# First token block projected on its own, full projections behind the first scores, second parts on POOL

## The diff under test

The loads of the projection weights are split in two (q, k1, k2 first). Block 0 is transposed, copied and multiplied with the three weights alone into two banks (first_bank), from which q0T and k0T are made. The transposes of blocks 1 to 3 follow, then the first scores, and behind them the full projections and V. The statistics of each block are now taken strictly in turn, and the inverse deviation is made for block 0 first and then for blocks 1 to 3. ScalarE makes the high parts after the first exponentials; VectorE makes the rests after the row maxima of fills 0 and 1; the second parts are made by POOL, each ahead of its own subtraction (ScalarE made them before). The padding of V is zeroed after the deviations. Three of twelve warm-up products go. The filler products of the later ticks write to another bank.

```diff
--- before.py
+++ after.py
@@ -127,7 +127,7 @@
     DOWN_LAG = 2
 
 
-    WARM_UP, KEEP_UP, KEEP_TICK = 12, 2, 2
+    WARM_UP, KEEP_UP, KEEP_TICK = 9, 2, 2
 
 
     EARLY, FLUSH_ROOM = 0, 0
@@ -266,7 +266,7 @@
         ident, identb = sb("ident", [P, P]), sb("identb", [P, P], BF16)
         maskf, maskb = sb("maskf", [P, P]), sb("maskb", [P, 4, P], BF16)
         headsel, qscale = sb("headsel", [P, G, NG]), sb("qscale", [P, G])
-        minus_half, minus_one = sb("minus_half", [P, 2]), sb("minus_one", [P, 1])
+        minus_half, minus_one = sb("minus_half", [P, NJ - 1]), sb("minus_one", [P, 1])
         zeros, warm = sb("zeros", [P, 512], BF16), sb("warm", [P, 1])
         wp = sb("wp", [P, 5 * D + E])
         lam_in, nlam = sb("lam_in", [P, H]), sb("nlam", [P, H])
@@ -309,11 +309,12 @@
         HB = [bank(f"H{i}") for i in range(HRING)]
         xt_banks = [XB] + S[:XT_RING - 1]
         item_banks, late_banks = HB + S[:RING - 1], [OB, S[RING - 1]]
-        proj_bank, n1t_bank = (YB, OB, HB[1]), (HB[0], S[2])
+
+        first_bank, proj_bank, n1t_bank = (HB[1], YB), (YB, OB, XB), (HB[0], S[2])
 
 
         ld_x = [sem(f"ld_x{j}") for j in range(2)]
-        ld_proj, ld_lam, ld_ffn = sem("ld_proj"), sem("ld_lam"), sem("ld_ffn")
+        ld_proj, ld_rest, ld_lam, ld_ffn = sem("ld_proj"), sem("ld_rest"), sem("ld_lam"), sem("ld_ffn")
         ld_down = sem("ld_down")
         consts, pads, mask_ready, lam_exp, qscale_ready = (
             sem("consts"), sem("pads"), sem("mask_ready"), sem("lam_exp"), sem("qscale_ready"))
@@ -323,6 +324,7 @@
         rs = {k: sem(f"rs_{k}") for k in kinds}
         n1_ready, n1t_full, n1t_evac = sem("n1_ready"), sem("n1t_full"), sem("n1t_evac")
         first_q, first_k, high_ready = sem("first_q"), sem("first_k"), sem("high_ready")
+        first_full = [sem(n) for n in ("first_q_full", "first_k_full")]
         proj_full, v_full = sem("proj_full"), sem("v_full")
         rest_ready, second_ready, parts_ready = sem("rest_ready"), sem("second_ready"), sem("parts_ready")
         parts_stored = [sem(f"parts_stored{m}") for m in range(3)]
@@ -380,7 +382,8 @@
                 return x[2 * c * P:2 * (c + 1) * P, :].rearrange("(j p) d -> p j d", p=P)
 
             sp.dma_start(xin[:, 0:2, :], x_pair(0)).then_inc(ld_x[0], 16)
-            sp.dma_start(wp[:, :], wproj).then_inc(ld_proj, 16)
+            sp.dma_start(wp[:, 0:3 * D], wproj[:, 0:3 * D]).then_inc(ld_proj, 16)
+            sp.dma_start(wp[:, 3 * D:], wproj[:, 3 * D:]).then_inc(ld_rest, 16)
 
             def load_up(src, sh, dst):
                 experts = dst[:, 2:, :].rearrange("p (e c) n -> p e (c n)", e=E)
@@ -467,14 +470,15 @@
                 gp.tensor_tensor(rstd[kind][:, b:b + 1], ve[kind][:, b:b + 1], minus_half[:, 0:1],
                                  ALU.pow).then_inc(rs[kind], 1)
 
+            for lo, hi in ((0, 1), (1, NJ)):
+                pool.wait_ge(st["in"], hi)
+                then_wait(gp.tensor_scalar(ve["in"][:, lo:hi], mv["in"][:, lo:hi, 1], 1.0, EPS, ALU.mult, ALU.add))
+                gp.tensor_tensor(rstd["in"][:, lo:hi], ve["in"][:, lo:hi], minus_half[:, 0:hi - lo],
+                                 ALU.pow).then_inc(rs["in"], 1)
             gp.memset(vpad[:, :, :, :], 0.0).then_inc(vpad_zeroed, 1)
-            for c in range(2):
-                pool.wait_ge(st["in"], 2 * (c + 1))
-                then_wait(gp.tensor_scalar(ve["in"][:, 2 * c:2 * (c + 1)], mv["in"][:, 2 * c:2 * (c + 1), 1], 1.0, EPS,
-                                           ALU.mult, ALU.add))
-                gp.tensor_tensor(rstd["in"][:, 2 * c:2 * (c + 1)], ve["in"][:, 2 * c:2 * (c + 1)], minus_half[:, :],
-                                 ALU.pow).then_inc(rs["in"], 1)
             for m in range(3):
+                pool.wait_ge(rest_ready, m + 1)
+                gp.tensor_copy(parts[:, m, 1, :], rest[:, m, :]).then_inc(second_ready, 1)
                 pool.wait_ge(second_ready, m + 1)
                 gp.tensor_tensor(parts[:, m, 2, :], rest[:, m, :], parts[:, m, 1, :],
                                  ALU.subtract).then_inc(parts_ready, 1)
@@ -535,21 +539,14 @@
             nc.scalar.copy(identb[:, :], ident[:, :])
             nc.scalar.copy(maskb[:, :, :], maskf[:, :].unsqueeze(1).broadcast_to([P, 4, P])).then_inc(mask_ready, 1)
 
-            for c in range(2):
-                act.wait_ge(n1t_full, c + 1)
-                nc.scalar.copy(n1T[:, 2 * c * P:2 * (c + 1) * P], n1t_bank[c][:, 0:2 * P]).then_inc(n1t_evac, 1)
-
-            for m in range(3):
-                act.wait_ge(proj_full, m + 1)
-                if m:
-                    nc.scalar.copy(k0T[:, m - 1, :], proj_bank[m][:, 0:P]).then_inc(first_k, 1)
-                nc.scalar.activation(parts[:, m, 0, :], proj_bank[m][:, :], ACT.Copy, scale=SCALE if m == 0 else 1.0
-                                     ).then_inc(high_ready, 1)
+            act.wait_ge(n1t_full, 1)
+            nc.scalar.copy(n1T[:, 0:P], n1t_bank[0][:, 0:P]).then_inc(n1t_evac, 1)
+            act.wait_ge(first_full[1], 1)
+            nc.scalar.copy(k0T[:, :, :].rearrange("p m n -> p (m n)"), first_bank[1][:, 0:2 * P]).then_inc(first_k, 1)
+            act.wait_ge(n1t_full, 2)
+            nc.scalar.copy(n1T[:, P:T], n1t_bank[1][:, 0:T - P]).then_inc(n1t_evac, 1)
             act.wait_ge(ld_lam, 16)
             nc.scalar.activation(lam_in[:, :], lam_in[:, :], ACT.Exp, scale=-1.0).then_inc(lam_exp, 1)
-            for m in range(3):
-                act.wait_ge(rest_ready, m + 1)
-                nc.scalar.copy(parts[:, m, 1, :], rest[:, m, :]).then_inc(second_ready, 1)
 
             for t in range(TICKS):
                 def exponentials(f):
@@ -567,6 +564,12 @@
                     act.wait_ge(abs_ready, abs_before[t - EXR + 1])
                 for f in todo[:1]:
                     exponentials(f)
+
+                if t == 0:
+                    for m in range(3):
+                        act.wait_ge(proj_full, m + 1)
+                        nc.scalar.activation(parts[:, m, 0, :], proj_bank[m][:, :], ACT.Copy,
+                                             scale=SCALE if m == 0 else 1.0).then_inc(high_ready, 1)
 
                 for bi in items_at.get(t - 1, ()):
                     k = number[bi]
@@ -648,23 +651,17 @@
             qscale_mark = note(v.tensor_reduce(qscale[:, :], headsel[:, :, :], AX.X, ALU.add))
             for c in range(2):
                 dve.wait_ge(ld_x[c], 16)
-                pair = (2 * c, 2 * c + 1)
-                marks = [sums("in", xin[:, b, :], b) for b in pair]
-                for b, sums_mark in zip(pair, marks):
-                    variance("in", b, sums_mark)
+                for b in (2 * c, 2 * c + 1):
+                    variance("in", b, sums("in", xin[:, b, :], b))
             for b in range(NJ):
-                dve.wait_ge(rs["in"], b // 2 + 1)
+                dve.wait_ge(rs["in"], 2 if b else 1)
                 normalise(n1[:, b, :], xin[:, b, :], "in", b).then_inc(n1_ready, 1)
 
             after(qscale_mark)
-            for m in range(3):
-                dve.wait_ge(high_ready, m + 1)
-                v.scalar_tensor_tensor(out=rest[:, m, :], in0=proj_bank[m][:, :], scalar=SCALE if m == 0 else 1.0,
-                                       in1=parts[:, m, 0, :], op0=ALU.mult, op1=ALU.subtract).then_inc(rest_ready, 1)
-                if m == 0:
-                    for i in range(G):
-                        v.tensor_scalar(q0T[:, i, :], proj_bank[0][:, 0:P], qscale[:, i:i + 1], None,
-                                        ALU.mult).then_inc(first_q, 1)
+            dve.wait_ge(first_full[0], 1)
+            for i in range(G):
+                v.tensor_scalar(q0T[:, i, :], first_bank[0][:, 0:P], qscale[:, i:i + 1], None,
+                                ALU.mult).then_inc(first_q, 1)
 
             def route(b, k):
 
@@ -710,10 +707,15 @@
             mark = {}
             sab_mark = rz_mark = negc_mark = 0
             row_max(0)
+            row_max(1)
             dve.wait_ge(lam_exp, 1)
             then_wait(v.tensor_scalar(lam_in[:, :], lam_in[:, :], 1.0, None, ALU.add))
             then_wait(v.reciprocal(lam_in[:, :], lam_in[:, :]))
             nlam_mark = note(v.tensor_scalar(nlam[:, :], lam_in[:, :], -1.0, None, ALU.mult))
+            for m in range(3):
+                dve.wait_ge(high_ready, m + 1)
+                v.scalar_tensor_tensor(out=rest[:, m, :], in0=proj_bank[m][:, :], scalar=SCALE if m == 0 else 1.0,
+                                       in1=parts[:, m, 0, :], op0=ALU.mult, op1=ALU.subtract).then_inc(rest_ready, 1)
             for t in range(TICKS):
                 def y_wait(use):
                     dve.wait_ge(y_full, y_number[use] + 1)
@@ -809,7 +811,8 @@
                     row_max(f)
                 short_steps(0)
                 for f in fills_at[t + 1][:1] if t + 1 < HEADS else ():
-                    row_max(f)
+                    if f > 1:
+                        row_max(f)
```

(35 more changed lines are left out.)

## The computation

```python
x = x + layernorm(attn(layernorm(x)))          # differential attention, 16 heads of 8
x = x + layernorm(ffn(layernorm(x)))           # 8 experts, top 2, and a shared one

def attn(x):
    q, k1, k2, v = (split_heads(x @ W.T) for W in (Wq, Wk1, Wk2, Wv))
    a1 = softmax(causal(q @ k1.T * SCALE)); a2 = softmax(causal(q @ k2.T * SCALE))
    a = a1 - sigmoid(lambda_logit) * a2
    a = a / maximum(sum(abs(a)), 1e-6)
    return merge_heads(a @ v) @ Wo.T

def ffn(x):                                    # comb: softmax scores of the top 2 experts
    y = sum(comb[:, e:e+1] * swiglu(x, w1[e], w2[e], w3[e]) for e in range(8))
    return y + swiglu(x, sw1, sw2, sw3)
```

## Baseline

| what | value |
|---|---|
| median of 2 runs | 206.82 us (206.01 to 207.64) |
| the profiled execution's own time | 206.82 us |
| its slowest core, span | 205.2 us |
| spans of the 8 cores | 198.3 to 205.2 us |
| granted TensorE clock, mean of the core | 0.915 |
| busy: TensorE / VectorE / ScalarE / POOL | 85% / 78% / 66% / 50% |
| busy in 10 to 20 us: TensorE / VectorE / ScalarE / POOL | 7.84 / 6.42 / 5.75 / 4.05 us |
| share of the DMA engines, 40 to 60 us | 0.96 |

### One profiled run, no edit

How to read it: one execution, slowest core, us unless ns; L and a number is a source line. 1 busy time by engine, 2 the same in 40 slices (tenths; PEclk the granted TensorE clock), 3 DMA queues, 4 the chain that set the end, 5 groups by cost and what they waited for, 6 DMA issues and landing times.

```text
span 205.2 us, 5450 instructions; the slowest of 8 cores (198.3 to 205.2 us)
## 1 busy us (share of the span) xinstructions
PE 173.5 (85%) x1400; PEld 133.9 (65%) x1400; DVE 159.9 (78%) x447; ACT 134.6 (66%) x444; POOL 103.3 (50%) x199
## 2 busy tenths in 40 slices
PE   6786965898499699899899698899894889999980
PEld 2234433466278398678478486678693789999980
DVE  1457689989877987789889989888996438879762
ACT  4147789987657575999998778998987132232210
POOL 6307000863775467656888888838884102222101
PEclk9979799658757979999999999999999699999999
DMA  4826323799997000000000000000000000000000
GB/s 113 261 70 162 109 82 106 142 282 123 126 231 148 0 5 0 3 3 3 2 2 3 0 0 19 2 3 0 0 3 3 16 0 0 3 2 2 3 13 13
DMA packets 14602, 10.55 MB, mean 51 GB/s; under 512 B 1068, under 2 KB 14444, under 8 KB 14572
## 3 DMA queue, kind: packets, MB, share of 16 engines
q1 hardware_dynamic: 14156, 10.07, 21.5%
q10 hardware_dynamic: 416, 0.14, 0.3%
HBM read 8.76 MB, written 1.44 MB: 50 GB/s over the span
## 4 chain that ended last, share of the span: by engine, by line
PE 43%; issue 19%; DVE 15%; POOL 13%; ACT 6%; DMA 2%; POOLq 1%; DVEq 1%; ACTq 0%
PE H L1018 10%; PE S L1018 5%; DVE nm L708 4%; POOL rz L501 4%; PE OB L1064 4%; ACT ex L560 4%; PE S L930 3%; PE OB L1086 3%; PE XB L1038 3%; PE S L1086 2%; PE S L945 2%; PE S L956 2%; POOL scaled L510 2%; DMA xin<-x 2%; POOL yacc L525 2%
## 5 line engine op out<-in xcount | busy, mean ns | idle before, releaser
L560 ACT ACTIVATE ex<-S,nm 128x128 f32<-128x128 f32 (+3 forms) x128 | 67.2, 538 | 14.0 <-DVE nm L708 13.5
L708 DVE TENSOR_REDUCE nm<-S 128x1 f32<-128x384 f32 (+3 forms) x88 | 54.6, 633 | 8.0 <-PE S L956 7.7
L930 PE MATMUL S<-k_stack,q_stack 72*128 72x256 bf16 (+2 forms) x96 | 30.9, 359 | 10.8 <-ACT ex L560 8.1
L501 POOL TENSOR_TENSOR rz<-Z,minus_one 128x1 f32<-128x1 f32 x48 | 27.6, 574 | 23.8 <-DVE ex L832 15.7
L1018 PE MATMUL H<-n2T,w1s 128*128 128x128 f32 x160 | 27.6, 297 | 3.0 <-DVE gact L853 2.6
L1038 PE MATMUL XB<-ident,ex 128*128 128x128 f32 x148 | 26.3, 296 | 2.2 <-ACT xT L591 2.2
L560 ACT ACTIVATION_READ_ACCUMULATOR ex<-S,nm 128x1 f32 x128 | 27.4, 214 | 0.0
L576 ACT ACTIVATE th<-H 128x256 f32<-128x256 f32 x40 | 15.8, 396 | 17.3 <-PE H L1018 14.6
L591 ACT COPY xT<-XB 128x512 f32<-128x512 f32 (+2 forms) x45 | 23.7, 526 | 5.0 <-PE XB L1038 4.9
L1018 PEld LDWEIGHTS H<-n2T,w1s 128*128 128x128 f32 x160 | 22.3, 202 | 6.6 <-issue 4.8
L832 DVE SCALAR_TENSOR_TENSOR ex<-ex,negc 128x128 f32<-128x128 f32 (+3 forms) x49 | 25.1, 525 | 1.0 <-POOL negc L502 0.4
(11 more groups left out here) (151 smaller groups left out, 287.7 us busy)
## 6 DMA issues: line engine op xcount, KB each, us to landing
k_stack<-k_parts SPq DMA_DIRECT2D x18, 96.0 KB
w1s<-w SPq DMA_DIRECT2D x1, 1408.0 KB, 8.9
w3s<-w SPq DMA_DIRECT2D x1, 1408.0 KB, 9.0
w2s<-w_full SPq DMA_DIRECT2D x1, 1024.0 KB, 9.3
q_stack<-q_parts SPq DMA_DIRECT2D x9, 96.0 KB
k_parts<-parts SPq DMA_DIRECT2D x6, 128.0 KB, 2.3
k_stack<-k_parts SPq DMA_DIRECT2D x12, 48.0 KB
q_parts<-parts SPq DMA_DIRECT2D x3, 128.0 KB, 2.3
```

The lines of the kernel that those rows point to most:

```text
L501: then_wait(gp.tensor_tensor(rz[:, i:i + 1], Z[:, zb, 1, h:h + 1], minus_one[:, :], ALU.pow))
L560: ins = nc.scalar.activation(ex[:, u % EXR, m, 0:N], S[f % RING][:, c * N:(c + 1) * N], ACT.Exp, bias=nm[:, u % NMR, m:m + 1], scale=1.0, ...
L708: v.tensor_reduce(dst, src, AX.X, ALU.max, negate=True).then_inc(nm_ready, 1)
L930: mm(sbank[:, c * N:(c + 1) * N], stacks[0][:, h, j * P:(j + 1) * P], stacks[1 + m][:, h, 0:N], start=(c == 0), stop=False, skip_group_che ...
```

## Timing with the edit

New time over old: 1.0221, so slower.

The kernel after takes 211.45 us (median of 11 runs, 209.74 to 213.17), the kernel before 206.55 us (median of 10, 205.35 to 211.07). The ratio is 1.0221, 95% interval 1.017 to 1.0271: slower by 2.2%, clear of noise, with the line of 2% inside the interval. The profiled execution of after took 212.09 us; its slowest core spans 210.2 us at a mean granted clock of 0.901.

A forecast was written before the change was run, and what follows sets the result against it. The prediction set an early gain of 2.0 to 2.4 us against TensorE's k_stack gate at 55 us, 1.2 to 1.5 later and partly or wholly absorbed; sum -0.5 us, giving 206.3 us, between 203.2 and 209.4.

The forecast's parts named there:

- the early scores: Head of the attention: full projections leave the stretch before the first scores, about 4.8 us earlier, of which 2.0 to 2.4 stays.
- the late stack loads: SyncE's queue: second parts on POOL delay the third parts, so stores, stack loads and w3 shift by 1.2 to 1.5 us.
- The first scores start near 10: TensorE, first block projected on its own: first scores near 10 us instead of 14.88, about 4.8 us earlier.
- The second exponentials at about 17.7 instead of 20.08, which leaves 2.0 to 2.4 us: ScalarE, after converting the full projections and copying V: the gain left at the head of the attention.
- POOL needs 5.5 us for three copies and three subtractions: POOL, second and third parts: three subtractions at 1.13 us each and three one-input passes at 0.69, 5.5 us together.
- Begun at about 15.3: POOL's start on the parts: about 15.3 us, so the third parts are done near 20.8 instead of 19.26.
- What the other engines have finished ahead by then takes up part or all of the shift: At 55 us: finished work of other engines absorbs part or all of the 1.2 to 1.5 us shift.
- The gate: TensorE's wait for k_stack, 2.2 us until 54.76 before the change, claimed to come 1.2 to 1.5 us later.
- The 4.5 us that the forecast gave the full projections: TensorE, behind the first scores: the three full projections run from about 11.9 to 16.4 us.
- The clock: Rival from the experiments, no chance given: fewer warm-up products lower TensorE's front clock; restoring them returns 207 to 208.5 us.

## Review

### Why the prediction was wrong

The forecast was 206.3 us, between 203.2 and 209.4, no change; measured were 211.45 against 206.55, slower by 2.2% and outside the range. It named both streams, the early scores and the late stack loads. It failed in two steps: it put the stack loads 1.2 to 1.5 us late where they came 4.24 us late, and it let work that other engines had finished ahead absorb that shift, where nothing was absorbed.

The main cause: q and k of the later blocks go through DRAM and come back as stacks, and SyncE begins to load them only when the last third part has been made and its store issued. The change makes these parts late. The loads begin at 22.75 us in place of 18.51 (means of the cores), and TensorE, which gets the stacks in groups of nine loads, then waits up to 5.62 us for the third group, until 47.45. The kernel before with one wait that holds SyncE's queue from the stack loads on to 22.83, and nothing of the change, took 210.36 us, ratio 1.0197 against the change's 1.0221.

Point by point:

- "The first scores start near 10": near. 10.47 in the mean, 11.08 in the slowest core. But the gain was not the 4.8 us of the forecast: 3.80 from slowest core to slowest core, and 2.64 in the mean, since the mean before was 13.11 and not 14.88.
- "The second exponentials at about 17.7 instead of 20.08, which leaves 2.0 to 2.4 us" (ScalarE's, for the second fill of scores): in the slowest core there was nothing, 20.25. Three of eight cores made the first scores in 2.08 us instead of 1.13, and in the slowest the full projections behind them ran from 13.91 to 18.79, not from 11.9 to 16.4. In the mean over the cores 0.75 us was left (17.56 against 18.31). With twelve warm-up products all cores made the first scores in 1.13 us and 2.01 us was left (16.30), the forecast's size, and yet the kernel took 212.21 us: this step was not the one that decided.
- "POOL needs 5.5 us for three copies and three subtractions": right. 17.52 to 23.15 is 5.63.
- "Begun at about 15.3": the term that was mis-sized. POOL began at 17.52. It waits for the first rest, this for ScalarE's first high part, and that (15.98, before 11.75) for the full projection behind the first scores and for the four exponentials of the first fill. So the stack loads shifted by 3.91 us in the slowest core and 4.24 in the mean, where 1.2 to 1.5 was forecast. The forecast had POOL begin 0.6 us earlier than the 15.88 of before; in the mean it began 2.08 us later (16.19 against 14.11), on top of the 2.31 us that its work grew.
- "What the other engines have finished ahead by then takes up part or all of the shift": wrong. The forecast of -0.5 us needed all of its own 1.2 to 1.5 us absorbed. With the loads held late in the kernel before, the early scores were missing, and the first FFN product still came at 61.78, against 62.54 in after and 58.43 before. Between the begin of the stack loads and that product lie 39.0 to 40.1 us in every kernel measured, wherever the first scores stand.
- The gate was looked for at 55 us, where TensorE waited 2.2 us before. The one that grew is the third group's, at 41 to 47 us. In the core that was read, it did not wait before; in five of the eight it did, 0.79 to 3.06 us, so there was no slack to take a later load.
- One core was read as if it stood for all. The slowest core before began its loads at 20.32, but the mean of eight is 18.51, so the forecast had a late core as its base. It was late by its clock: it made the first two of the three full projections in 1.90 and 1.92 us, at a granted clock of 0.50 from 10 to 12 us, where six other cores took 1.02 to 1.10 at 1.00. The 4.5 us that the forecast gave the full projections carry this slow pace.

Of the 4.24 us of lateness, three kernels tell the parts. With the second parts moved to POOL in the kernel before, the loads begin at 18.53: 0.02. With block 0 projected on its own as well, but the full projections ahead of the first scores, 20.27: 1.74 more. With the full projections behind the first scores (after), 22.75: 2.48 more. The steps depend on their order: taken back from after, the move to POOL is worth 0.52 us. The second of them has a part that was not taken apart: it holds the small products, the copies, the strictly sequential statistics and the shorter warm-up together. Cores at the full clock alone give much the same steps: loads at 18.00 before (six cores), 19.85 with the full projections ahead of the scores (five), 21.98 in after (four). In these cores the full projections start at 10.82 in the second of the three kernels, in place of 9.19 before, so 1.6 of its 1.85 us lie ahead of them, in the new order of the input block. This kernel's median (210.3 us) is also 2 us more than its loads explain, and that stays open.

The clock was the strongest rival. With the three warm-up products put back, all cores made the first scores at the full clock, and the kernel took 211.54 to 214.76 us. Inside after, the four cores 0, 4, 5 and 7, which ran the front at the full clock, begin their loads at 21.98 in the mean; the six cores of before that did so, at 18.00. The lateness is 4.0 us without any clock in it. The spans of such cores tell the same: 201.6 us before (six cores), 205.0 in after (four), 205.1 with the loads held in the kernel before (seven). A slow front does go with a long core, 204.7 us for the two of before and 209.2 for the three of after, but both kernels have such cores: the mean span of all eight grew by 4.4 us, that of the full-clock cores by 3.4, so about 1 us at most is left for the clock in these two executions. The other rival, that the transfer of the w3 weights right behind the third group of loads makes that group land late, fell too: with w3 issued one group later the kernel took 211.16 us. Why that group's last loads land 5 to 7 us after their issue stays open.

The Trainium skill, in "DMA: Bandwidth & Descriptors", section "Anatomy of one DMA — SWDGE (gpsimd) path", says that the DMA engines do not wait on semaphores, and that such a wait lies with the issuing sequencer, before dispatch. The runs agree: one wait of SyncE ahead of the first stack load moved the issue of w3, which needs nothing of the stacks, from 35.67 to 38.88 us in the mean.

### What to carry to other kernels

Before work is brought forward, ask which of the streams that leave the front ends last at the next gate. Here a queue with 16.4 us of serial issues (27 loads) started from the last of nine parts, and what made these parts late was paid: 4.24 us of lateness, 4.9 us of time, although TensorE got its first scores 2.64 us earlier. A single added wait that makes a suspected stream late, in the unchanged kernel, tells in one run whether lateness of that stream is enough to cost the time. Read such marks on all cores: the slowest one has an offset of its own, here from a low clock at the front.

### What was not expected of the hardware

The cores of one execution run the same front at different clocks. In after, cores 1, 2 and 3 made the first scores in 2.08 us and the others in 1.13 to 1.14, with the same program; before, two of eight made the full projections at the lower clock. Windows of core 3 and of core 4 of after over the same time (columns: window, its length, busy us and count of PE, PEld, DVE, ACT and POOL, granted clock, DMA share, GB/s):

```profile
13.00:16.00 3.00, 3.00 (x7) 1.48 (x6) 1.80 (x5) 1.41 (x9) 0.00 (x0) 0.50 0.00 0
```

```profile
13.00:16.00 3.00, 3.00 (x15) 1.85 (x15) 1.91 (x6) 2.94 (x12) 0.01 (x1) 1.00 0.00 0
```

Both are busy all the time, at 0.50 and 1.00 of full speed, that is 1.2 and 2.4 GHz, and issue 7 and 15 matmuls (core 3 is still at the full projections, core 4 gets through them and V and begins the next scores of the first block). The durations are the surer sign: core 1 has a clock of 1.00 in its rows from 8 to 18 us, and yet takes 2.08 us for the first scores and 1.91 for the pair of products behind them, like core 3. The Trainium skill, "TensorE: Matmul & The Clock Gate", section "Part 1: The HAM clock gate", lists these two as the array's cold and warm clock; the two rows show one each.

SyncE takes 2.58 us to issue three loads of q_stack and 2.87 for the six of k_stack behind them, 0.86 and 0.48 us each, although within a group of loads both kinds move the same number of bytes (24 rows by the same heads and 256 tokens in bfloat16). The third group's loads are twice as large, and its issues take as long as the second group's: 2.38 and 3.04 us against 2.39 and 2.93. So in these three groups the form of a load, not its size, goes with the pace of the queue; in the fourth group it does not hold (6.18 us for the six of k_stack in the same core). POOL copies 128x512 float32 to bfloat16 in 0.61 us and subtracts with the same shape in 1.15.
